# Six of sixteen token groups turned on TensorE, sections of 12, 12, 12, 12, 12 and 4 tiles, and all routed sums through the spare bank

## What was changed

The sections become 12, 12, 12, 12, 12 and 4 tiles, and the order of the units changes with them. The first six groups of x are turned on TensorE through banks of the gate and the sums (and split by ScalarE and VectorE) and no longer by DMA; the other ten are still turned by DMA. The buffers for the parts of x are used in turn, with no extra place. The routed sums of every group now go through the spare bank as transposes, also those of the last two groups, which were added in the bank of the shared sums. The converted expert weights are loaded at their units. All tables of the recurrence are set anew: step 0 stands in unit 40 where it stood in unit 31, state 200 in unit 138 (it was in 152), and state 235 in unit 153. The tables are left out of the diff but for the lines of one table after unit 151.

```diff
 
 EXPERT, SHARED, DRAIN = "expert", "shared", "drain"
-SECTIONS = (8, 12, 12, 12, 12, 8)
+SECTIONS = (12, 12, 12, 12, 12, 4)
 GROUP = 4
...
 
-ORDER = ((SHARED, 0, 0, 8), (SHARED, 1, 0, 4), (EXPERT, 0, 0, 12), (SHARED, 1, 4, 12), (EXPERT, 1, 0, 16),
-         (SHARED, 2, 0, 12), (EXPERT, 2, 0, 16), (SHARED, 3, 0, 12), (EXPERT, 3, 0, 16),
-         (SHARED, 4, 0, 12), (EXPERT, 4, 0, 16), (EXPERT, 5, 0, 12), (SHARED, 5, 0, 8))
+ORDER = ((SHARED, 0, 0, 12), (SHARED, 1, 0, 4), (EXPERT, 0, 0, 16), (SHARED, 1, 4, 12), (EXPERT, 1, 0, 16),
+         (SHARED, 2, 0, 8), (EXPERT, 2, 0, 16), (SHARED, 2, 8, 12), (EXPERT, 3, 0, 16), (SHARED, 3, 0, 12),
+         (EXPERT, 4, 0, 16), (SHARED, 4, 0, 12), (EXPERT, 5, 0, 8), (SHARED, 5, 0, 4))
 UNITS = []
 FIRST_PAIR = []
...
-AHEAD = [FIRST_SHARED[_q] < FIRST_PAIR[section_of(_q * GROUP)] for _q in range(N_GROUPS)]
+AHEAD = [True] * N_GROUPS
 FINISH = [FIRST_SHARED[_q] + GROUP for _q in range(N_GROUPS)]
-for _q, _u in zip(range(14), (27, 31, 51, 54, 57, 79, 82, 85, 107, 110, 113, 137, 140, 143)):
+for _q, _u in enumerate((36, 39, 42, 60, 62, 65, 83, 86, 89, 104, 107, 111, 132, 135, 138, 151)):
     FINISH[_q] = _u
 SUM_AT = {_q: [FINISH[_q] + 2, FINISH[_q] + 3] for _q in range(N_GROUPS) if AHEAD[_q]}
 
 
-HOME = [0, 1, 2, 3, None] + [(_q - 1) % 4 for _q in range(5, N_GROUPS)]
-PLACE = [0, 1, 2, 3, 4, 0, 1, 2, 5, 3, 4, 0, 1, 2, 5, 3]
-PREP_UNIT = dict(zip(range(N_GROUPS), (-1, -1, -1, -1, 3, 18, 22, 27, 44, 52, 54, 72, 80, 82, 100, 108)))
-LOGITS_UNIT = [1, 10, 31, 58, 86, 114]
-RANKS_AFTER = [3, 3, 4, 4, 4, 4]
+PREP_UNIT = dict(zip(range(N_GROUPS), (-1, -1, 1, 3, 16, 17, 20, 30, 31, 40, 52, 53, 76, 78, 85, 106)))
+LOGITS_UNIT = [2, 9, 34, 56, 90, 111]
+RANKS_AFTER = [3, 3, 3, 4, 4, 4]
 NEXT_LEAD = 5
 
 
 SCATTER_AT = [[_f + _j * _a // _b for _j in range(_n)] for _n, _f, _a, _b in zip(
-    SECTIONS, (6, 16, 38, 64, 92, 120), (1, 1, 1, 1, 1, 1), (2, 2, 1, 1, 1, 1))]
+    SECTIONS, (7, 17, 39, 63, 96, 118), (1, 1, 1, 1, 2, 1), (2, 1, 1, 1, 3, 1))]
 GATHER_AT = [[_f + _j * _a // _b for _j in range(_n)] for _n, _f, _a, _b in zip(
-    SECTIONS, (24, 48, 76, 104, 133, 144), (1, 1, 1, 1, 3, 1), (2, 2, 2, 2, 4, 2))]
+    SECTIONS, (32, 56, 80, 100, 128, 148), (1, 1, 1, 1, 1, 1), (2, 2, 2, 2, 2, 2))]
 
 
...
+    (152, 0): ((HIGH, 233),), (152, 1): ((STEP, 233),), (152, 5): ((HIGH, 234),), (153, 0): ((STEP, 234),),
+    (153, 6): ((HIGH, 235), (STEP, 235),),
+    (154, 1): ((HIGH, 236), (STEP, 236), (FILL, 60), (FILL, 61), (HIGH, 237), (STEP, 237),),
...
         NXS = max(a + b for a, b in zip(SECTIONS, SECTIONS[1:])) // GROUP
         xs = sb("xs", [P, NXS, 2, KC, G], F16)
...
-                return xs[:, NXS - 1].rearrange("p h k s -> p (h k s)").rearrange("p (j h c) -> p j h c", j=GROUP, h=2)
-            return x_parts[:, HOME[q]]
+            return x_parts[:, q % NXP]
 
         def halves_free(eng, q):
 
-            before = [r for r in range(q) if HOME[r] == HOME[q]]
-            if before:
-                scattered(eng, section_of(before[-1] * GROUP))
-                turned(eng, before[-1])
+            if q >= NXP:
+                scattered(eng, section_of((q - NXP) * GROUP))
+                turned(eng, q - NXP)
 
         lg = sb("lg", [P, NJ, E])
...
@@ -705,7 +732,20 @@
 
         def turned(eng, q):
 
-            eng.wait_ge(s_xs[q % NXP], (q // NXP + 1) * (16 * GROUP))
+            if q < N_TURN:
+                eng.wait_ge(s_xslo, KC * (q + 1))
+            else:
+                eng.wait_ge(s_xs[q % NXP], len(range(q, N_TURN - 1, -NXP)) * (16 * GROUP))
+
+        def tokens_free(eng, q):
+
+            eng.wait_ge(s_xlo, 2 * q + 2)
+            if q < N_TURN:
+                eng.wait_ge(s_turnx, q + 1)
+
+        def turn_banks(q):
+
+            return y_ps if q == 1 else gate_ps
 
         def scattered(eng, n):
...
-        CONV_SLOT = [-1, -1, 0, 1, 2, 4, 6, 7, 8, 9, 10]
-        N_FIRST = 4
+        CONV_SLOT = [-1, -1, 0, 2, 4, 6, 8, 9, 10, 11, 13]
+        TURN_UNIT = {2: 1, 3: 3, 4: 5, 5: 7}
+        N_TURN = TILE0[2] // GROUP
         CONSTANTS_AT, SETUP_AT = FIRST_PAIR[0] + 2, FIRST_PAIR[0] + 3
...
             def load_res(q):
@@ -848,17 +889,13 @@
 
             def turn_x(q, tiles=(0, 1, 2, 3)):
 
-                before = [r for r in range(q) if PLACE[r] == PLACE[q]]
-                if before:
-                    sp.wait_ge(s_up, FIRST_SHARED[before[-1]] + MID)
-                elif PLACE[q] == NXS - 1:
-                    scattered(sp, section_of(EXTRA * GROUP))
-                    turned(sp, EXTRA)
+                if q >= NXS:
+                    sp.wait_ge(s_up, FIRST_SHARED[q - NXS] + MID)
                 for i in range(2):
...
@@ -902,10 +939,11 @@
                              ).then_inc(s_yw[u.nth % NYS], 16)
 
             def prepare(at):
-                for q in range(N_FIRST, N_GROUPS):
+                for q in range(NXT, N_GROUPS):
                     for i in range(2):
                         if PREP_UNIT[q] + i == at:
-                            turn_x(q, (2 * i, 2 * i + 1))
+                            if q >= N_TURN:
+                                turn_x(q, (2 * i, 2 * i + 1))
                             if i == 1 and q + NXT < N_GROUPS:
                                 load_x(q + NXT)
...
                 prepare(u.i)
+                for n in range(NSTAGE + N_SHARED_CONV, len(CONV)):
+                    if CONV_SLOT[n - NSTAGE] + 1 == u.i:
+                        load_weight(n)
                 if MISC.get(u.i, (None,))[0] == OUT:
                     store(MISC[u.i][1])
...
 
             for q in range(NXT):
                 load_x(q)
-            turn_x(0)
             for n in range(N_ACT_LOADS, NSTAGE):
                 load_weight(n)
-            turn_x(1)
-            load_weight(NSTAGE)
-            load_weight(NSTAGE + 1)
-            turn_x(2)
-            load_weight(NSTAGE + 2)
-            turn_x(3)
-            for q in range(NXT, N_FIRST):
-                load_x(q + NXT)
             for k in range(KC):
                 sp.dma_start(al[:, k:k + 1], alpha.rearrange("(k p a) -> k p a", p=P, a=1)[k]).then_inc(s_small, 16)
             sp.dma_start(gb_in[:], gate_b.rearrange("(a c) -> a c", a=1).broadcast_to([2, C])).then_inc(s_small, 16)
             sp.dma_start(gw, gate_w.rearrange("(k p) c -> p k c", p=P)).then_inc(s_gw, 16)
-            for n in range(NSTAGE + N_SHARED_CONV, len(CONV)):
+            for n in range(NSTAGE, NSTAGE + N_SHARED_CONV):
                 load_weight(n)
             for u in UNITS:
...
 
+            def turn_high(q):
+
+                act.wait_ge(s_turnx, q + 1)
+                for k in range(KC):
+                    nc.scalar.activation(xs[:, q, 0, k, :], turn_banks(q)[k][:], ACT.Copy, scale=0.5).then_inc(s_xshi, 1)
+
             def act_sigmoid(n):
...
                     shared_high(before)
+                for q in TURN_UNIT:
+                    if u.i == TURN_UNIT[q]:
+                        turn_high(q)
                 gap()
                 for q in range(N_GROUPS):
...
                 for i in range(2):
                     x_high(q, i)
-                if q < N_ACT_LOADS:
-                    src, _, a, k, w = conv_parts(CONV[q])
-                    act.dma_start(stage[:, q].rearrange("p (k w) -> p k w", k=k), src).then_inc(s_stage[q], 16)
-            for q in range(NXT):
-                act.wait_ge(s_xlo, 2 * q + 2)
-                act.dma_start(x_tok[:, q].rearrange("p j c -> p (j c)"), x_in[q + NXT]).then_inc(s_x[q], 16)
+                src, _, a, k, w = conv_parts(CONV[q])
+                act.dma_start(stage[:, q].rearrange("p (k w) -> p k w", k=k), src).then_inc(s_stage[q], 16)
+                if q == 0:
+                    turn_high(0)
+            tokens_free(act, 0)
+            act.dma_start(x_tok[:, 0].rearrange("p j c -> p (j c)"), x_in[NXT]).then_inc(s_x[0], 16)
             for n in range(N_ACT_LOADS):
                 conv(n)
-            for q in range(NXT, N_FIRST):
-                for i in range(2):
-                    x_high(q, i)
+            turn_high(1)
+            tokens_free(act, 1)
+            act.dma_start(x_tok[:, 1].rearrange("p j c -> p (j c)"), x_in[NXT + 1]).then_inc(s_x[1], 16)
             act.wait_ge(s_condt, 1)
...
                                          halves(q)[:, 2 * i:2 * i + 2, 0, :], ALU.mult, ALU.subtract
                                          ).then_inc(s_xlo, 1)
+
+            def turn_low(q):
+
+                for k in range(KC):
+                    dve.wait_ge(s_xshi, KC * q + k + 1)
+                    dve.scalar_tensor_tensor(xs[:, q, 1, k, :], turn_banks(q)[k][:], 0.5, xs[:, q, 0, k, :],
+                                             ALU.mult, ALU.subtract).then_inc(s_xslo, 1)
 
             def logits(n):
...
-                dve.scalar_tensor_tensor(part, by_token(spare), HALVED, part,
+                dve.scalar_tensor_tensor(part, by_token(spare), 0.5, part,
```

(112 more changed lines are left out.)

585 lines of the change are left out of this document (271 added, 314 removed), and 6 rows, old and new, of the table OUT_AT.

## What the kernel has to compute

```python
# layer 1: xf is x as 8192 tokens; a shared expert, and 2 of 8 routed experts for each token
shared = jax.nn.silu(xf @ w1) * (xf @ w3) @ w2
s = jax.nn.sigmoid((jnp.concatenate([xf, tf], axis=-1) @ router_W).astype(jnp.float32))
sel_scores = s + router_bias
_, topk_idx = jax.lax.top_k(sel_scores, K)
...
h = jax.nn.gelu(jnp.einsum('nc,ech->enh', xf, W1e), approximate=False)
y = jnp.einsum('enh,ehc->enc', h, W2e)
routed = jnp.einsum('ne,enc->nc', combine, y)
return ((shared + routed) / (N_SHARED + K)).reshape(Bb, Tt, C)
# layer 2: one step for each of the 256 tokens of a sequence, all 32 sequences together
def step(h, z_t):
    gate = jax.nn.sigmoid(h @ Wh.T + z_t @ Wz.T + b)
    h_new = jnp.tanh(h * leak + gate * z_t)
    return (h_new, h_new)
# both
x = x + _L0_cond_ref(...)
x = x + _L1_cond_ref(cond_1024, x, ...)
```

## Where the time went without the edit

| | before |
|---|---|
| time, median of 3 runs | 874.3 us |
| time of the profiled execution | 875.61 us |
| its span, first to last instruction | 873.9 us |
| mean granted TensorE clock | 0.927 |
| TensorE matmuls busy | 735.6 us (84%) |
| VectorE busy | 550.6 us (63%) |
| ScalarE busy | 464.3 us (53%) |
| GpSimd busy | 271.2 us (31%) |

### Its profile

One profiled execution on the slowest core, in us unless ns is written; L12 is line 12 of the kernel. 1 busy time (PEld: TensorE's weight loads), 2 busy tenths in 40 slices (PEclk: granted clock), 3 DMA queues, 4 the chain that ended last, 5 costly groups with the idle time before them and its releaser, 6 DMA issues.

```text
span 873.9 us, 23962 instructions
## 1 busy us (share of the span) xinstructions
PE 735.6 (84%) x8642; PEld 524.2 (60%) x8642; DVE 550.6 (63%) x1998; ACT 464.3 (53%) x1329; POOL 271.2 (31%) x285
## 2 busy tenths in 40 slices
PE   1967598889889999999999999999999899854443
PEld 0423484468764658885567885657888775543332
DVE  4565263568645888666778676678664678744443
ACT  3545264355664566675466675457676365533332
POOL 1026047600537500646500565600513734000000
PEclk9989699999999999999999999999999999956555
DMA  9967779825874935885934784723779943000000
GB/s 201 294 194 206 203 191 289 207 64 114 208 189 154 210 46 113 215 201 169 208 46 99 203 201 152 166 44 75 200 183 201 246 148 104 26 13 25 13 13 25
DMA packets 180180, 127.99 MB, mean 146 GB/s; under 512 B 132419, under 2 KB 160869, under 8 KB 180069
## 3 DMA queue, kind: packets, MB, share of 16 engines
q1 hardware_dynamic: 164132, 82.35, 40.3%
q0 software_dynamic: 14384, 41.96, 16.4%
q10 hardware_dynamic: 1552, 2.15, 1.0%
HBM read 39.90 MB, written 55.84 MB: 110 GB/s over the span
## 4 chain that ended last, share of the span: by engine, by line
PE 53%; DVE 13%; ACT 9%; issue 3%; DMA 3%; POOL 0%; SPq 0%; DVEq 0%; ACTq 0%; POOLq 0%
PE bank L1613 51%; ACT hs_high L1150 2%; DVE pre L1438 2%; DVE taken L1435 2%; ACT th L1142 2%; PE bank L1809 2%; DVE hid_low L1384 1%; DMA y_got<-y_slots_even,where 1%; DVE zs_low L1422 1%; DVE r_part L1399 1%; DVE zq L1417 1%; DVE hs_low L1444 1%; DMA x_res<-in_x_dram 1%; DVE r_sum L1403 1%; ACT full L1091 1%
## 5 line engine op out<-in xcount | busy, mean ns | idle before, releaser
L1613 PE MATMUL bank<-xe,w1e_high 128*128 128x128 f16 x1360 | 216.9, 220 | 18.2 <-DMA xe<-x_slots_even 15.1
L1613 PE MATMUL bank<-xs,w_high 128*128 128x512 f16 x512 | 171.2, 390 | 28.6 <-DMA xs<-x_parts 13.9
L1613 PE MATMUL bank<-xe,w1e_low 128*128 128x128 f16 x680 | 146.7, 220 | 0.0
L1384 DVE TENSOR_TENSOR hid_low<-full,hid_high 128x512 f16<-128x512 f32 (+1 forms) x152 | 103.1, 678 | 64.0 <-ACT hid_high L1095 40.8
L1613 PEld LDWEIGHTS bank<-xe,w1e_high 128*128 x1360 | 114.6, 97 | 37.6 <-issue 25.8
L1613 PE MATMUL bank<-hs_high,gwt_high 128*128 128x32 f16 x1024 | 80.3, 180 | 62.8 <-ACT hs_high L1150 61.3
L1142 ACT ACTIVATE th<-bank 128x64 f32<-128x64 f32 x256 | 57.0, 223 | 128.9 <-PE bank L1613 125.0
L1613 PEld LDWEIGHTS bank<-hs_high,gwt_high 128*128 128x128 f16 x1024 | 66.2, 99 | 93.7 <-ACT hs_high L1150 89.1
L1435 DVE SCALAR_TENSOR_TENSOR taken<-th,zq 128x64 f32<-128x64 f32 x256 | 57.4, 224 | 84.2 <-ACT th L1142 81.6
L1150 ACT ACTIVATE hs_high<-pre 128x64 f16<-128x64 f32 x256 | 65.3, 255 | 84.6 <-DVE pre L1438 79.7
L1000 POOL TENSOR_TENSOR fence_pool<-zero 128x1 f32<-128x1 f32 x12 | 2.7, 226 | 329.6 <-issue 198.6
(11 more groups left out here) (155 smaller groups left out, 1726.1 us busy)
## 6 DMA issues: line engine op xcount, KB each, us to landing
y_slots_even<-y_pair SPq DMA_DIRECT2D x41, 256.0 KB
y_slots_odd<-y_pair SPq DMA_DIRECT2D x41, 256.0 KB
x_res<-in_x_dram SPq DMA_DIRECT2D x16, 512.0 KB, 4.6
out_dram<-o_tok SPq DMA_DIRECT2D x32, 256.0 KB, 3.0
x_tok<-in_x_dram SPq DMA_DIRECT2D x14, 512.0 KB, 5.1
x_slots_odd<-zeros POOLq DMA_DIRECT2D x1, 4096.0 KB, 14.7
x_slots_even<-zeros POOLq DMA_DIRECT2D x1, 3072.0 KB, 13.5
y_got<-in_L_cond_W1e_dram SPq DMA_DIRECT2D x4, 512.0 KB, 5.2
```

The costliest lines, as they stand in the source:

```text
L1384: dve.tensor_tensor(hid[1][:, u.i % NR, some], full32[:, u.i % 2, some], hid[0][:, u.i % NR, some], ALU.subtract).then_inc(s_lo, 1)
L1613: return pe.matmul(out_ap, w, mov, start=start, stop=stop, skip_group_check=True)
```

## A guess before measuring

Matmuls set the pace up to about 750 us, then the recurrence's step latency. 874 - 80 - 7 - 12 + 18 + 6 + 3 + 6 = 808 us, put at 811 as denser steps may wait more; range 794 to 831 us.

## Timing with the edit

Faster: a run takes 3.3% less time than it did.

The changed kernel takes 847.53 us (median of 10 runs, 845.89 to 849.13). The kernel before, run beside it on the same chip, takes 875.41 us; the ratio is 0.967, with a 95% interval of 0.9646 to 0.9694. The profiled spans are 846.6 and 873.9 us, 27.3 us apart. The change is a gain, but the time lies above 831 us, the upper end of the forecast's range.

A forecast was written before the change was run, and what follows sets the result against it.

The forecast's parts named there:

- start, until the first shared unit's activation: Before the first unit: x turned on TensorE should be there about when the first weight is, 7 us less.
- units between the first and the last shared one, without steps: 12 us less from filled waiting, against 6 us for transposes of x and about 3 us for moved outputs.
- steps moved among them: 37 steps moved into the units cost TensorE only their matmuls, 0.30 us each plus fills: 18 us.
- the end behind the last unit: Some 20 steps left for 57, 80 us less; 6 us back for states waiting on the last group's gather and sum.
- Four more shared units ahead of the first expert: At the start, they should fill about 12 of the 15 us TensorE waits for the first scattered rows.
- Two small terms of that row: Inside the units: 16 pairs of transposes of x at 0.38 us, 6 us, and moved outputs, about 3 us.

## Looking back

### Why the prediction was wrong

The forecast was 811 us, in a range of 794 to 831; the kernel takes 847.5 us, against 875.4 us before. The direction was right, and for the reason forecast, the shorter end; the gain was 28 us where 63 were forecast. Cut at the first and the last shared unit, the two profiles give this account (us):

| part | forecast | measured |
|---|---|---|
| start, until the first shared unit's activation | -7 | -4.1 |
| units between the first and the last shared one, without steps | -12 + 6 + 3 = -3 | +33.2 |
| steps moved among them | +18 | +11.2 |
| the end behind the last unit | -80 + 6 = -74 | -67.6 |
| sum | -66 | -27.3 |

The start was off by 3 us. x turned on TensorE is there early, but TensorE then waits 6.5 us for the low half of the first weight, made by VectorE. In three variants of the changed kernel with the same start this first activation came at 20.8 to 22.7 us, 4.7 to 6.6 us earlier than before, so executions alone differ here by about 2 us.

The end held. 24 steps are left behind the last shared unit where 57 were, and it shrinks from 125.1 to 57.5 us. The forecast counted 20 steps.

The moved steps cost less time than forecast, though not less work. With the recurrence left out, the units take 607.3 us in the old kernel and 640.5 us in the changed one, with it 721.4 and 765.8 us. So 199 steps cost 114.1 us and 232 steps 125.3 us: the 33 moved steps cost 11.2 us, 0.34 us each. The steps add 17.9 us more of busy time on TensorE in the changed kernel than in the old one, but 6.7 us less of waits: some of the moved work went into waits that the changed units have anyway, which the forecast had not counted on. In the trace a step's eight matmuls of 32 columns on the high half of the state start 25 ns apart (212.96 to 213.16 us). The Trainium skill, in "TensorE: Matmul & The Clock Gate", section "Wait — 56ns, not 53.3ns?", says that starts don't come closer than about 25 ns however few columns a matmul has; the trace agrees.

The step that failed is the second row, in two terms. Four more shared units ahead of the first expert were to fill 12 of the 15 us for which TensorE waits for scattered rows; they filled 0.3 us. And the new sections and order were to cost nothing anywhere else, a term that the forecast put at nothing without a reason. Of the 36.2 us between -3 and +33.2, about 12 belong to the first term and about 24 to the second.

The new sections and order, with the tables set for them, are the main cause of the missing gain. Without any step the units take 33.2 us longer. With the old sections, order and tables put back into the changed kernel, and its turned x (five groups in place of six) and its sums through the spare bank kept, the units took 608.6 us without steps: 31.9 us of the 33.2 are gone. This is the price of the order as its tables were set. Moving one entry of one table, the unit in which one group of x is split, took the same kernel from 624.3 to 608.6 us; whether better tables would make the new order cheap was not tried.

What the traces show of it:

- The first expert's wait stayed at 14.8 us (15.1 before). A first section of 12 tiles needs 24 scatters of GpSimd where 8 tiles needed 16; they take 35.5 us for 21.7, and the further shared units only made up for them. In both kernels the shared units run out at about the end of the last scatter, and 14.0 us pass from the first transposed read of the scattered rows to TensorE's first matmul on them. With that section's pairs read from a cleared block, free of the scatter, the kernel took 834.4 us, 13 us less, and the units between the first and the last shared one took 12.1 us less. So about 12 us were there to be had; the change did not take them.
- Without steps, TensorE loses the 31.9 us in two ways: it is busy 12.9 us longer on about as many matmuls, with 71.7 us at 1.2 GHz where the old order put back has 51.2, and it waits 19.1 us longer. The waits that grew are of many kinds: for low halves of the hidden layer (6.4 to 13.6 us), outputs (0 to 9.3), x turned by DMA (2.1 to 8.0) and scattered rows of later sections (0 to 5.4).
- With steps, sums come late too. The shared runs became 16, 8, 8, 4, 12, 12 and 4 units long, in place of 12, 8, 12, 12, 12 and 8. Sums that had mostly lain in shared units now often lie between expert units, which are shorter and carry dense steps. TensorE's waits for them rose from 4.4 to 13.3 us. At 213 us VectorE works without a pause and still hands over two sums 0.96 and 0.59 us late. With half of each sum left out these waits fell to 7.2 us and the kernel took 838.1 us; its interval touches that of the changed kernel, so this part is indicated, not fixed. It is no part of the 33.2 us: without steps the waits for sums are 5.7 us in the changed kernel and 3.6 us in the old one.
- Waits also come with a lower clock. In the trace's clock records TensorE runs at 1.2 GHz for 54.6 us of the changed kernel's units, for 34.1 us of the old one's. Its matmuls fill 41.0 and 16.8 us of these, which is about 12 us of work lost more (an estimate, half of the 24.2 us). The longest piece, 17.1 us, begins within the 14.8 us wait, and the old kernel has one as long at its own. Of the nine shortest pieces, five come right behind waits for sums of 0.5 to 1.2 us. The transposes of the sums are not the main reason: with full matmuls in their place 47.8 us are left at 1.2 GHz. The Trainium skill, in "TensorE: Matmul & The Clock Gate", section "HAM oscillation — how this bites in real kernels", says that waits between pieces of work can drop TensorE's clock so that each next piece starts slow; the trace agrees at the 14.8 us wait, ahead of which matmuls of 512 columns last 0.38 us and behind which they last 0.63 us at first.

How the 31.9 us divide among the tables of routing, scatter, gather, sums and outputs was not tried and stays open.

One gain was missed in the forecast's sum: the routed sums are transposes now, 128 matmul records where 256 were. With the full matmuls put back the kernel took 856.0 us, 8.5 us more. The second row is 33.2 us in spite of it. Two small terms of that row were priced high: the forecast took 9 us for transposes of x and moved outputs from a row's duration of 0.38 us a pair, but the next matmul there starts 0.22 us after the pair, which makes about 5 us.

### What to carry to other kernels

When a change moves work out of a latency-bound end and reorders the stretch that takes it up, price the new order by itself: run both orders with the moved work left out and compare. Here the 33 moved steps cost 11 us, and the order that made room for them, with its tables, cost 32 us. Then look for single table entries that cost much: one of them was worth 15.7 us here.

A larger section gives a scatter more cover and makes it longer too. Compare the time of the added scatters with that of the added units that cover them, before counting a wait as filled, and look at what lies behind the last scatter: here 8 more scatters took 13.8 us more, the wait stayed at 15 us, and 14 us of it were the read behind them. And look where the sums of each section fall: a run of units that is too short hands them to units with less slack.

### What the runs showed of the hardware

The sums as transposes with the plain identity leave half as many matmul records in the trace as full matmuls with the scaled identity in 32-bit floats (128 for 256), and the 128 records put back cost 8.5 us, 0.07 us each (9.8 us of busy time), in a stretch where TensorE is busy for 89% of the time (683.4 of 765.8 us).

GpSimd's scatters of the first section stand one behind the other: each takes at least 0.96 us, and 0.30 us more, which the profile puts down to issue, pass before the next. At that rate 24 in a row would take about 30 us; they took 35.5 us, and 16 took 21.7 us.
